# Zero-padded softmax rows and constants' row, a longer row of early dummy products, other load and instruction order in a two-layer graph attention kernel

**Trace summary.** The page is one execution under the profiler, slowest core; times in us unless marked ns, Lnnn a source line. Parts: engine busy times, 40 slices in busy tenths (PEclk is TensorE's granted clock), DMA queues, the critical chain, the costliest instruction groups (busy, mean ns, idle before and its releaser), DMA issues.

```text
span 99.3 us, 1820 instructions; the slowest of 8 cores (96.8 to 99.3 us)
## 1 busy us (share of the span) xinstructions
PE 90.3 (91%) x506; PEld 78.4 (79%) x506; DVE 70.6 (71%) x274; ACT 59.9 (60%) x143; POOL 35.4 (36%) x65
## 2 busy tenths in 40 slices
PE   2583999999999999999999999999999999999920
PEld 2472978997999988998978798988899898888510
DVE  0433738799987678876789436998449797789990
ACT  5032419599896969897793963928669624462200
POOL 3040580919900852019530400363027401604220
PEclk9999999999999999999999999999999999999996
DMA  2489998893000000000000000000001123020334
GB/s 56 125 131 293 291 257 115 125 345 118 0 7 3 0 0 7 0 0 0 0 0 0 0 3 10 0 0 0 0 3 49 56 97 121 18 87 0 143 141 142
DMA packets 5810, 6.81 MB, mean 69 GB/s; under 512 B 805, under 2 KB 4134, under 8 KB 5800
## 3 DMA queue, kind: packets, MB, share of 16 engines
q1 hardware_dynamic: 5800, 6.70, 24.3%
HBM read 4.60 MB, written 2.10 MB: 67 GB/s over the span
## 4 chain that ended last, share of the span: by engine, by line
PE 74%; DVE 7%; DMA 6%; issue 5%; ACT 2%; SPq 2%; POOL 1%; DVEq 1%; ACTq 0%; POOLq 0%
PE banks L939 10%; PE banks L942 10%; PE banks L940 10%; PE banks L948 8%; DMA xs<-x_dram 6%; PE banks L1021 6%; PE banks L1031 5%; PE banks L1087 5%; PE banks L1022 5%; PE banks L1093 3%; PE banks L1041 3%; PE banks L1002 3%; DVE hb L756 2%; DVE xs L763 2%; PE banks L1071 2%
## 5 line engine op out<-in xcount | busy, mean ns | idle before, releaser
L939 PE MATMUL banks<-w_hi,h_hi 128*128 128x258 f32 (+1 forms) x64 | 24.2, 388 | 0.0
L940 PE MATMUL banks<-w_lo,h_hi 128*128 128x258 f32 (+1 forms) x64 | 21.0, 339 | 0.0
L498 ACT ACTIVATE h<-banks,rstd 128x512 f32<-128x512 f32 x16 | 11.0, 687 | 12.0 <-PE banks L942 10.0
L942 PE MATMUL banks<-w_hi,h_lo 128*128 128x258 f32 (+1 forms) x64 | 16.5, 339 | 0.0
L303 POOL TENSOR_TENSOR h<-h,const_all 128x512 f32<-128x512 f32 x8 | 10.2, 1283 | 12.7 <-ACT h L498 12.7
L948 PE MATMUL banks<-ident,xn 128*128 128x128 f32 x64 | 11.3, 296 | 3.0 <-DVE xn L642 3.0
L939 PEld LDWEIGHTS banks<-w_hi,h_hi 128*128 128x128 f32 x64 | 12.1, 189 | 1.3
L940 PEld LDWEIGHTS banks<-w_lo,h_hi 128*128 128x128 f32 x64 | 12.1, 189 | 1.2
L942 PEld LDWEIGHTS banks<-w_hi,h_lo 128*128 128x128 f32 x64 | 10.9, 188 | 1.4
L948 PEld LDWEIGHTS banks<-ident,xn 128*128 128x128 f32 x64 | 7.9, 149 | 4.8 <-DVE xn L642 4.0
L1021 PE MATMUL banks<-w_hi,h_hi 128*128 128x384 f32 x28 | 10.2, 364 | 0.0
(11 more groups left out here) (90 smaller groups left out, 184.5 us busy)
## 6 DMA issues: line engine op xcount, KB each, us to landing
out_dram<-xs SPq DMA_DIRECT2D x7, 256.0 KB, 2.1
xs<-x_dram SPq DMA_DIRECT2D x6, 256.0 KB, 7.5
adjts<-adjt_dram SPq DMA_DIRECT2D x8, 128.0 KB, 6.3
w_f<-w_wk_dram SPq DMA_DIRECT2D x3, 256.0 KB, 5.2
xs<-x_dram SPq DMA_DIRECT2D x4, 128.0 KB, 4.4
w_f<-wv_t_dram SPq DMA_DIRECT2D x1, 256.0 KB, 6.3
wvt_f<-w1v_t_dram SPq DMA_DIRECT2D x1, 256.0 KB, 6.4
out_dram<-xs SPq DMA_DIRECT2D x2, 128.0 KB, 1.9
```

Of the source, the lines that this page charges most:

```text
L498: act.activation(h01[:, p % R, g], banks[:, H01_BANK[p][g]], ACT.Copy, scale=rstd1[:, p, g:g + 1]).then_inc(h01_saved[g], 1)
L939: nc.tensor.matmul(out_, h_hi[:, c, g], w_hi_[:, c], start=c == 0, stop=False)
L940: nc.tensor.matmul(out_, h_hi[:, c, g], w_lo_[:, c], start=False, stop=False)
L942: last = nc.tensor.matmul(out_, h_lo[:, c, g], w_hi_[:, c], start=False, stop=c == C - 1)
```

**Timings so far.**

| what | value |
|---|---|
| three runs | 100.70, 101.49, 101.48 us; median 101.48 us |
| profiled execution, its own time | 101.09 us |
| its span, slowest core (core 0) | 99.3 us |
| spans of all cores | 96.8 to 99.3 us |
| TensorE busy | 90.3 us (91%) |
| VectorE, ScalarE, GpSimd busy | 70.6, 59.9, 35.4 us |
| TensorE, busy in 15 to 90 us | 75 of 75 us |
| VectorE, ScalarE, busy in 20 to 30 us | 9.44 and 9.34 of 10 us |
| granted clock, 0 to 95 us | 1.00 |
| wait of TensorE for the first transposes' input (`xn`, line 642) | 3.0 us in 3 waits, longest 1.7 us |
| end of the last product, of the last VectorE operation | 95.6 and 97.0 us |

**Computes.**

```python
h = relu(layernorm(x))
# layer 0
qk = einsum('bnd,ed->bne', h, W_qk); q, k = split(qk, 2)     # 64 each
v = einsum('bnd,ed->bne', h, W_v)
scores = einsum('bnd,bmd->bnm', q, k) / 8
w = softmax(sum(scores * adj, axis=-1, keepdims=True), axis=1)   # one weight per node
x = x + w * v
# layer 1
h = relu(layernorm(x))
Xw = h @ Wv + bv
sj, si = Xw @ aw[:d, 0], Xw @ aw[d:, 0]
e = leaky_relu(sj[:, None, :] + si[:, :, None] + ab[0], 0.2)
alpha = adj * exp(e)
T = alpha / (sum(alpha, -1, keepdims=True) + 1e-12)
H = 0; Xk = h
for k in range(3):
    H = H + Xk @ Wk[k] + bk[k]; Xk = T @ Xk
x = x + relu(H)
```

**Modification.**

- `wprob`, the softmax weights of two graphs, becomes a tile of 128 partitions, cleared once, of which the first two are written; its transpose takes all 128 rows and gives 128 columns. `const_row` and the row of ones become 128 partitions in the same way.
- The dummy products read a tile `warm` that VectorE fills first, so they don't wait for GpSimd's constants; before the first real transpose there are seven, then one and four more (four and, later, two before).
- The load of the second pair of x stands right behind that of wqk, and the first adjacency behind wv. The first q/k products stand behind the first transpose of the second pair.
- The order of calls on every engine and the bank tables are other ones.

```diff
@@ -75,7 +75,7 @@
         bv_row, aw_row, ab_row = sb("bv_row", [1, D]), sb("aw_row", [1, 2, D]), sb("ab_row", [1, 1])
         bk_row, bk_part = sb("bk_row", [1, K, D]), sb("bk_part", [1, D])
         e_prod, e_sum = sb("e_prod", [1, 2, D]), sb("e_sum", [1, 1])
-        ones_row, const_row, const_all = sb("ones_row", [1, P]), sb("const_row", [1, D + 1]), sb("const_all", [P, D + 1])
+        ones_all, const_row, const_all = sb("ones_all", [P, P]), sb("const_row", [P, D + 1]), sb("const_all", [P, D + 1])
 
 
         xs = sb("xs", [P, PAIRS, G, D])
@@ -94,7 +94,8 @@
         wcol = sb("wcol", [P, PAIRS, G])
         wbias, wexp = sb("wbias", [G, PAIRS]), sb("wexp", [G, PAIRS, N])
         wden, wrec = sb("wden", [G, PAIRS]), sb("wrec", [G, PAIRS])
-        wprob = sb("wprob", [G, PAIRS, N])
+        wprob = sb("wprob", [P, PAIRS, N])
+        warm = sb("warm", [P, P])
 
 
         stats1, mv1 = sb("stats1", [P, PAIRS, G, 6]), sb("mv1", [P, PAIRS, G, 2])
@@ -121,7 +122,7 @@
             return banks[0:G, SCORE_BANK[p], 0:N]
 
         def score_cols(p):
-            return banks[:, SCORE_BANK[p], N:N + G]
+            return banks[:, SCORE_BANK[p], N:2 * N]
 
         def logit_rows(p):
             return banks[:, LOGIT_BANK[p], 0:G * N].rearrange("p (g n) -> p g n", g=G)
@@ -221,10 +222,10 @@
             load_x_half(0, 0)
             load_x_half(0, 1)
             load_wqk()
-            load_adjt(0)
             load_x_half(1, 0)
             load_x_half(1, 1)
             load_wv()
+            load_adjt(0)
             load_x(2)
             load_w2()
             load_fold()
@@ -262,10 +263,10 @@
                                pattern=[[-1, P]], channel_multiplier=1).then_inc(consts, 1)
             pool.memset(eps_c[:, :], EPS).then_inc(consts, 1)
             pool.memset(mhalf[:, :], -0.5).then_inc(consts, 1)
-            pool.memset(ones_row[:, :], 1.0).then_inc(consts, 1)
-
+            pool.memset(ones_all[:, :], 1.0).then_inc(consts, 1)
             pool.memset(p2s[:, :, :, PS:PS + 1], 1.0).then_inc(consts, 1)
-            pool.wait_ge(consts, 6)
+            pool.memset(const_row[:, :], 0.0).then_inc(consts, 1)
+            pool.wait_ge(consts, 7)
 
             def deviation0(p):
                 if p < BY_GRAPH:
...
@@ -687,7 +689,7 @@
                 dve.wait_ge(wexp_ready, p + 1)
                 dve.reciprocal(out=wrec[:, p:p + 1], in_=wden[:, p:p + 1]).then_inc(wrec_ready, 1)
                 dve.wait_ge(wrec_ready, p + 1)
-                dve.tensor_scalar(out=wprob[:, p], in0=wexp[:, p], scalar1=wrec[:, p:p + 1], scalar2=None,
+                dve.tensor_scalar(out=wprob[0:G, p], in0=wexp[:, p], scalar1=wrec[:, p:p + 1], scalar2=None,
                                   op0=ALU.mult).then_inc(wprob_ready, 1)
 
...
+            dve.memset(warm[:, :], 1.0).then_inc(blank, 1)
+            dve.memset(wprob[:, :, :], 0.0).then_inc(blank, 1)
+            norm_half(0, 0)
             norm_half(0, 1)
-            norm_half(0, 0)
             norm_half(1, 0)
             norm_half(1, 1)
-            scores(0)
             split_w0()
+            split_half(1)
             statistics0(2)
...
@@ -982,6 +986,8 @@
 
             def turn_half(p, g, **free):
                 bank_free(**free)
+                if p == 0:
+                    pe.wait_ge(consts, 2)
                 pe.wait_ge(half_xn[g], p + 1)
                 turn(turned(HALF_BANK[p][g]), xn0[:, p], (g,)).then_inc(half_turned[g], 1)
 
@@ -1047,8 +1053,10 @@
                 nc.tensor.transpose(score_rows(p), wcol[:, p], ident[:, :]).then_inc(wt_done, 1)
 
             def softmax_to_columns(p):
+                if p == 0:
+                    pe.wait_ge(blank, 2)
                 pe.wait_ge(wprob_ready, p + 1)
-                nc.tensor.transpose(score_cols(p), wprob[:, p], ident[0:G, 0:G]).then_inc(wb_done, 1)
+                nc.tensor.transpose(score_cols(p), wprob[:, p], ident[:, :]).then_inc(wb_done, 1)
 
             def transpose_xn1(p, **free):
                 bank_free(**free)
@@ -1104,174 +1112,176 @@
 
             def spread_constants(**free):
                 bank_free(**free)
+                pe.wait_ge(consts, 7)
                 pe.wait_ge(bk_row_ready, 1)
                 pe.wait_ge(e_row_ready, 1)
-                nc.tensor.matmul(banks[:, CONST_BANK, 0:D + 1], ones_row[:, :], const_row[:, :],
+                nc.tensor.matmul(banks[:, CONST_BANK, 0:D + 1], ones_all[:, :], const_row[:, :],
                                  start=True, stop=True).then_inc(const_done, 1)
 
             def warm_up(n, b):
                 for _ in range(n):
-                    nc.tensor.matmul(banks[:, b, 0:P], ident[:, :], ident[:, :], start=True, stop=True)
-
-            pe.wait_ge(consts, 6)
+                    nc.tensor.matmul(banks[:, b, 0:P], warm[:, :], warm[:, :], start=True, stop=True)
+
+            pe.wait_ge(blank, 1)
+            warm_up(7, 7)
+            turn_half(0, 0)
+            warm_up(1, 7)
+            turn_half(0, 1)
             warm_up(4, 7)
-            turn_half(0, 1)
-            turn_half(0, 0)
+            turn_half(1, 0)
+            first_qk(0)
             first_qk(1)
-            first_qk(0)
-            turn_half(1, 0)
+            turn_half(1, 1)
+            first_v(1)
+            adjacency_k(0, 0)
+            first_v(0)
             adjacency_k(0, 1)
-            adjacency_k(0, 0)
-            warm_up(2, 7)
-            first_v(1)
-            turn_half(1, 1)
-            scores_to_rows(0)
-            first_v(0)
             qkv_hi(1, 1)
             qkv_hi(1, 0)
+            scores_to_rows(0)
+            qkv_lo(1, 1)
+            qkv_lo(1, 0)
+            transpose_xn0(2)
+            fold_logit_weights()
+            adjacency_k(1, 1)
             softmax_to_columns(0)
-            transpose_xn0(2)
-            qkv_lo(1, 0)
-            qkv_lo(1, 1)
-            fold_logit_weights()
+            qkv_hi(2, 0)
             qkv_hi(2, 1)
-            qkv_hi(2, 0)
+            adjacency_k(1, 0)
+            transpose_xn0(3)
             qkv_lo(2, 1)
-            transpose_xn0(3)
-            adjacency_k(1, 0)
...
```

More of the change, by code:

```diff
@@ L36, in build @@
     BY_GRAPH = 2
[L37 to L48, removed]
+    QKV_BANK = ((3, 4), (1, 0), (3, 4), (7, 5), (4, 2), (1, 7), (3, 6), (6, 3))
+    V_BANK = (7, 6)
+    HALF_BANK = ((0, 1), (2, 5))
+    TURN0_BANK = (None, None, 6, 2, 0, 5, 6, 4)
+    TURN1_BANK = (1, 4, 7, 0, 1, 6, 6, 6)
+    SCORE_BANK = (5, 6, 3, 0, 2, 1, 4, 3)
+    LOGIT_BANK = (5, 2, 5, 4, 5, 5, 5, 1)
+    P2_BANK = ((6, 1), (5, 5), (5, 2), (4, 5), (1, 5), (2, 0), (3, 1), (4, 2))
+    H01_BANK = ((5, 7), (4, 1), (7, 0), (1, 2), (1, 4), (2, 7), (2, 3), (7, 3))
+    S2_BANK = ((7, 0), (5, 0), (0, 7), (6, 7), (4, 0), (5, 4), (6, 5), (1, 6))
+    S1_BANK = ((7, 2), (5, 5), (1, 4), (0, 1), (7, 6), (0, 2), (4, 0), (7, 5))
+    FOLD_BANK, CONST_BANK = 7, 2
     with ExitStack() as ctx:
@@ L316, in sum_biases @@
                 pool.wait_ge(bk_part_ready, 1)
-                pool.tensor_tensor(out=const_row[:, 0:D], in0=bk_part[:, :], in1=bk_row[:, 2],
+                pool.tensor_tensor(out=const_row[0:1, 0:D], in0=bk_part[:, :], in1=bk_row[:, 2],
                                    op=ALU.add).then_inc(bk_row_ready, 1)
@@ L337, in _ @@
             deviation0(1)
+            deviation0(2)
+            deviation0(3)
             sum_biases()
[L339 to L342, removed]
             split_w01(0)
-            split_logit_weights()
             split_w01(1)
             deviation0(4)
+            deviation0(5)
+            split_logit_weights()
+            split_w2()
+            deviation1(0)
             deviation1(1)
             logit_bias(0)
-            deviation0(5)
             deviation0(6)
+            logit_bias(1)
+            add_biases(0)
+            deviation1(2)
+            deviation1(3)
+            add_biases(1)
+            logit_bias(2)
             deviation0(7)
[L352 to L355, removed]
+            logit_bias(3)
             deviation1(4)
             deviation1(5)
-            logit_bias(2)
-            logit_bias(3)
+            add_biases(2)
+            add_biases(3)
             deviation1(6)
             logit_bias(4)
-            add_biases(1)
-            add_biases(2)
+            add_biases(4)
+            deviation1(7)
             logit_bias(5)
-            add_biases(3)
-            add_biases(4)
             logit_bias(6)
-            deviation1(7)
+            logit_bias(7)
             add_biases(5)
-            logit_bias(7)
             add_biases(6)
@@ L533, in _ @@
+            save_constants()
+            split_h1(0)
+            center0(5)
+            softmax_exp(2)
+            split_h0(5)
+            save_qkv(4, 1)
+            softmax_exp(3)
+            save_h01(0, 1)
+            save_qkv(4, 0)
+            save_p2(0, 1)
             save_p2(0, 0)
-            save_p2(0, 1)
-            save_qkv(4, 1)
-            save_qkv(4, 0)
```

(260 more changed lines are left out.)

255 lines of the change are left out of this document (87 added, 168 removed).

**Outcome.** Run time went down by 3.5%.

The changed kernel takes 97.95 us (median of 4 runs, 97.22 to 100.17); the kernel before, beside it, took 101.44 us (100.70 to 101.49). The ratio is 0.9648, 95% interval 0.9564 to 0.9732: faster by 3.5%. The forecast was 99.3 us (97.6 to 101.4).

What follows compares the result with a forecast made beforehand. TensorE, without idle time from about 10 to 93 us, was taken to set the end by its row's beginning, speed and tail; 101.48 - 2.9 (earlier start) + 0.7 (costs) gives 99.3 us, 97.6 to 101.4 us in 8 of 10 cases.

Steps and rivals of the forecast that it cites:

- eight softmax transposes with 128 columns for 2 may cost 0.3 us: TensorE's row: widening the eight softmax transposes from 2 to 128 columns was to cost 0.3 us in all.
- the twelve dummies bring the fast rate before the second pair arrives: TensorE, 1 to 8 us: twelve new dummies, about 0.5 us each, fill most of it, so the fast rate is there.
- this pause: TensorE before the second pair: the pause costs the fast rate again, and the time stays near 101.4 us.
- the split products start at 13.0 us, 2.9 us earlier: TensorE's beginning: closed row starts near 9.5 us and reaches the split products near 13.0 us instead of 15.87 us.
- VectorE and ScalarE can't all follow, which takes off another 0.4 us: 20 to 30 us: VectorE and ScalarE, 93 to 94% busy, can't all come 2.9 us earlier; 0.4 us off the gain.
- the way to a slower time: 15 to 45 us: delayed first scores make TensorE wait longer than the front saves, 102.6 us; slower by over 1%: 0.08.
- less 0.7 us: Taken off the gain at the beginning: 0.3 us for the softmax transposes and 0.4 us for busy VectorE and ScalarE.

**Why the prediction was right in its range and wrong in its sum.**

**The outcome and its main cause.** The kernel went from 101.44 to 97.95 us. The largest part is the padding: the eight small transposes of softmax weights (2 rows) and the constants' product (1 row) became products of 128 rows. With that alone the kernel before took 99.3 us beside 101.11 us (1.8 us less), and with that alone taken out of the changed kernel the time rose from 97.95 to 100.39 us (2.5 us more by the ratios, 0.9893 against 0.9648). The second part is the early dummy products: with four instead of twelve before the second pair, the changed kernel took 99.55 us, 1.8 us more by the ratios; added to the padded kernel before they gave 0.7 us, which is not clear of the noise. What is left to the new load and instruction order is 0.8 us by the ratios, and it is not distinguishable from nothing. (Ratios are those to the kernel before, measured beside each kernel.)

**Step: eight softmax transposes with 128 columns for 2 may cost 0.3 us.** This step failed, in sign and in size. The eight transposes give back 1.7 us by their places in the timeline, and with the constants' product, which the prediction left out, 2.1 us by places and 1.8 to 2.5 us of the kernel's time. The prediction counted columns streamed, and took a TensorE that reads as busy for 75 of 75 us as one that loses nothing. In the timeline the small transpose, from the product ahead of it to the one behind, made one such stretch 0.23 us longer than the padded one at the same place of the same order (1.20 against 0.97 us; 0.18 to 0.23 us at the eight places), and the constants' product 0.38 us longer. Two kernels that turn the softmax with a plain product, both with 2 columns, and differ only in its rows took 102.15 us (2 rows) and 99.57 us (128 rows), so it is the rows and not the columns. The sign stood in the trace of the kernel before. These are all the waits of its weight loads that the profile lists from 17 to 88 us on its slowest core (line: us in total, times, longest):

```profile
PEld banks L1051 <- issue: 1.1, 5, 0.3
PEld banks L1021 <- issue: 0.3, 1, 0.3
PEld banks L1109 <- issue: 0.2, 1, 0.2
```

Line 1051 is the 2-row transpose, line 1109 the 1-row constants' product, and the one load of line 1021 stands right behind it. "issue" says that they waited for nothing that the profile shows. The Trainium skill, "TensorEngine Tiling (Array Packing)", section "Tiling Modes", says that a change of the tiling mode drains TensorE; if a 2-row operand runs in another mode than its 128-row neighbours, which no run here shows, it would by that statement pay twice, on the way in and out. The traces agree in that the time is lost on both sides of the small transpose (0.10 of the 0.23 us ahead of it, 0.13 us behind); that a drain is the mechanism is not shown.

**Step: the twelve dummies bring the fast rate before the second pair arrives.** Right on seven of eight cores: the eight records of the first q/k products took 1.06 us there, and 1.91 to 1.92 us on all eight cores with only four dummies. Wrong on the core that sets the time of the profiled execution: its second pair came late, TensorE paused between 7.5 and 8.7 us, and the granted clock was 0.50 (1.2 GHz) from 9 to 12 us. Two other cores paused for 1.35 and 1.42 us and kept the fast rate, so what decides it stays open. The prediction had named this pause, as a way to lose the gain on all cores; it took part of it on one. The Trainium skill, "TensorE: Matmul & The Clock Gate", section "Part 1: The HAM clock gate", has the same two levels, 1.2 GHz idle and 2.4 GHz busy; the trace agrees with 0.24 us for a dummy record early and 0.13 us later.

**Step: the split products start at 13.0 us, 2.9 us earlier.** Those are the first products of the second pair with split weights, from where TensorE's row of work is closed. The term was too large on the core that starts last, which sets the time: 13.9 instead of 15.9 us, 2.0 us earlier. The missing 0.9 us is as much as its first q/k products took more at the slow rate (1.92 against 1.06 us). At the median of the cores the start came at 11.3 instead of 14.6 us.

**Step: VectorE and ScalarE can't all follow, which takes off another 0.4 us.** Right in kind, too small. The cores of the changed kernel that started their split products at 10.5 to 10.7 us ended their last product at 90.4 to 91.0 us, those that started at 11.8 and 12.2 us at 90.6 and 90.9 us: up to about 12 us an earlier start gave nothing. Core 4 started at 10.5 us and waited 1.2 us for the first softmax weights and 0.9 us for the fourth pair's low parts (the `h_lo` that VectorE makes). Its waits from 12 to 24 us, and what VectorE did ahead of them:

```profile
PE banks L1059 <- DVE wprob L692: 1.2, 1, 1.2
PE banks L1037 <- DVE h_lo L668: 0.9, 1, 0.9
```

```profile
14.47 0.75 DVE L650 BATCH_NORM_STATS2 stats<-xs 128x6 f32<-128x256 f32 x2 [1.86 <-DMA xs<-x_dram]
...
15.31 0.27 DVE L692 TENSOR_SCALAR wprob<-wexp,wrec 2x128 f32<-2x128 f32 x1
```

VectorE stood 1.86 us for a load of x ahead of the softmax in its order, so TensorE, now early, ran into the DMA. With the padding in the kernel before, the early dummies moved the median start by 3.2 us and the time by only 0.7 us. The new order doesn't shorten the stretch from the first split product to the last product either: on the four cores that start last it took 78.7 to 78.9 us, in the padded old order 77.7 to 78.3 us. On the slowest core of the changed kernel TensorE waits in it for the second pair's scores (0.50 us) and for the fourth pair's low parts (0.26 us), and it does the same with four dummies, where it starts at 15.6 us; so these waits belong to the new order and not to the early start. They are in small what the prediction had named as the way to a slower time.

So the forecast of 99.3 us had a gain of 2.9 us at the beginning, less 0.7 us. Measured by parts taken out or put in alone, the dummies are worth 0.7 to 1.8 us and the padding 1.8 to 2.5 us. That the range held the time was luck: a gain taken too large stood beside one that was missed, and the missed one is the larger part of what came.

**What to carry to other kernels.**

In a closed row of full-height products, pad the odd small operand to 128 rows with zeros and look at the stretch between its neighbours' starts, not at its own columns or duration: here 2 rows cost 0.18 to 0.23 us more than 128. A busy share of 100% doesn't say that the row is tight; here the loss showed as idle time of the weight loads put down to "issue" (1.1 us in 5 places). Before crediting an earlier start, ask of every core which load or softmax the row runs into next, and whether the core that sets the time gets that start at all.

**What the runs showed of the hardware that was not expected.**

- The price of a product between products of 128 rows depended on its own rows: with 2 rows the time was 102.15 us, with 128 rows 99.57 us, the columns and the number of records the same. Neighbours of another height were not tried.
- The granted clock read 1.00 from 0 to 4 us of the changed kernel, while the dummy records took 0.24 us each against 0.13 us after 6 us; from 9 to 12 us on the slowest core it read 0.50, with the first q/k products at 1.92 us for 8 records. So the reading missed the slow stretch at the start and showed the one that followed a pause; the records' own spacing showed both. The windows of core 2, whose granted clock reads 1.00 up to 93 us:

```profile
0.00:4.00 4.00, 2.94 (x14) 2.95 (x14) 2.01 (x7) 1.28 (x1) 1.22 (x11) 1.00 0.47 134
4.00:8.00 4.00, 3.59 (x28) 3.16 (x27) 2.68 (x13) 1.52 (x4) 0.97 (x2) 1.00 0.68 166
```
